# Causal mask and row maximum subtraction of the self attention on GpSimd, cross softmax woven into the self attention on VectorE

### Which function is being tuned?

```python
# attention: every token attends over its own 16 heads (the head axis is the "sequence")
scores = jnp.einsum('...hqd,...hkd->...hqk', qb, kb) / jnp.sqrt(d)      # 16 x 16 per token, d = 16
mask = jnp.tril(jnp.ones((16, 16)))
scores = jnp.where(mask == 0, -1e9, scores)
w = jax.nn.softmax(scores, axis=-1)
ob = jnp.einsum('...hqk,...hvd->...hqd', w, vb)   # k and v are summed apart: sum(w) * sum(v)

x = _layernorm(x + self_attention(x))
x = _layernorm(x + cross_attention(x, ctx_2048))  # int8 fake-quantised q and output projections,
                                                  # softmax over the 64 context rows, 16 heads
x = _layernorm(x + moe(x))                        # 16 experts, top 4 of 2 groups, shared expert
```

### What does the change do?

The mask and the subtraction move to GpSimd. GpSimd's order in a turn is now: the products of quads 3 and 2, the mask of tile a, the products of quad 0, the subtraction of tile a, the products of quad 1. VectorE keeps the row maximum. The cross softmax (`c_max`, `c_prob`), which stood in the last weave, behind `attn`, now goes step by step with the cross mix and the self attention, ahead of the latter. The semaphores are the same; the first raw reduction waits for the earlier tile's subtraction.

```diff
--- before.py
+++ after.py
@@ -899,23 +899,42 @@
                 pool.wait_ge(veps_done, t.n + 1)
                 g.tensor_tensor(rstd_[:], veps_[:], neg_half[:], ALU.pow).then_inc(rstd_done, 1)
 
-            def self_products(t):
+            def self_products(t, quads):
 
 
                 pool.wait_ge(S["qk_sb"], t.n + 1)
                 free(pool, S["raw_ready"], t.n - 1)
                 q, k = (qk[:, t.slot, n * DIM:(n + 1) * DIM].rearrange("p (h d) -> p h d", d=HEAD_D) for n in range(2))
-                for r in range(QUADS):
+                for r in quads:
                     m = 4 * (r + 1)
                     shape = [P, 4, m, HEAD_D]
                     last = g.tensor_tensor(products(t, r), q[:, 4 * r:4 * r + 4].unsqueeze(2).broadcast_to(shape),
                                            k[:, 0:m].unsqueeze(1).broadcast_to(shape), ALU.mult)
-                last.then_inc(S["qk_prod"], 1)
+                return last
+
+            def causal_mask(t):
+                pool.wait_ge(S["raw_ready"], t.n + 1)
+                g.tensor_tensor(raw_diagonal, raw_diagonal, causal[:].unsqueeze(1).broadcast_to([P, QUADS, 4, 4]), ALU.add)\
+                    .then_inc(S["masked_ready"], 1)
+
+            def shift_scores(t):
+                pool.wait_ge(S["max_ready"], t.n + 1)
+                free(pool, S["exp_self"], t.n)
+                g.tensor_tensor(shifted[:], raw, row_max[:].unsqueeze(2).broadcast_to([P, HEADS, HEADS]),
+                                ALU.subtract).then_inc(S["shift_ready"], 1)
 
             def emit(t, i):
                 a_, c, d = t.later(-1), t.later(-3), t.later(-4)
                 if live(i, 0):
-                    self_products(t)
+                    self_products(t, (3, 2))
+                if live(i, 1):
+                    causal_mask(a_)
+                if live(i, 0):
+                    self_products(t, (0,))
+                if live(i, 1):
+                    shift_scores(a_)
+                if live(i, 0):
+                    self_products(t, (1,)).then_inc(S["qk_prod"], 1)
                 if live(i, 1):
 
                     pool.wait_ge(S["k_t_sb"], a_.n + 1)
@@ -1084,22 +1103,16 @@
                 yield
 
             def self_scores(t, quads):
+                free(dve, S["shift_ready"], t.n)
                 for r in quads:
                     last = v.tensor_reduce(raw[:, 4 * r:4 * r + 4, 0:4 * (r + 1)], products(t, r), axis=X, op=ALU.add)
                 return last
 
             def self_softmax(t):
                 n = t.n + 1
-                dve.wait_ge(S["raw_ready"], n)
-                v.tensor_tensor(raw_diagonal, raw_diagonal, causal[:].unsqueeze(1).broadcast_to([P, QUADS, 4, 4]), ALU.add)\
-                    .then_inc(S["masked_ready"], 1)
-                yield
                 dve.wait_ge(S["masked_ready"], n)
                 v.tensor_reduce(row_max[:], raw, axis=X, op=ALU.max).then_inc(S["max_ready"], 1)
                 yield
-                dve.wait_ge(S["max_ready"], n)
-                v.tensor_tensor(shifted[:], raw, row_max[:].unsqueeze(2).broadcast_to([P, HEADS, HEADS]),
-                                ALU.subtract).then_inc(S["shift_ready"], 1)
                 yield
 
             def self_mix(t):
@@ -1287,8 +1300,8 @@
                 those((cross_query, b, 2), (router_max, d, 4))
                 if live(i, 1):
                     self_scores(a_, range(QUADS - 1, QUADS)).then_inc(S["raw_ready"], 1)
-                those((self_attend, a_, 1), (cross_mix, c, 3))
-                those((cross_softmax, b, 2), (router, d, 4), (self_out, a_, 1), (cross_out, c, 3))
+                those((cross_mix, c, 3), (cross_softmax, b, 2), (self_attend, a_, 1))
+                those((router, d, 4), (self_out, a_, 1), (cross_out, c, 3))
                 if i == LAST - 2:
                     choices(0, i - 4)
```

### What did one profiled run look like?

How to read it: one execution, slowest core, us unless ns; L and a number is a source line. 1 busy time by engine, 2 the same in 40 slices (tenths; PEclk the granted TensorE clock), 3 DMA queues, 4 the chain that set the end, 5 groups by cost and what they waited for, 6 DMA issues and landing times.

```text
span 1376.3 us, 25317 instructions
## 1 busy us (share of the span) xinstructions
PE 1037.6 (75%) x6008; PEld 725.5 (53%) x6009; DVE 937.4 (68%) x2735; ACT 457.4 (33%) x1219; POOL 663.1 (48%) x885
## 2 busy tenths in 40 slices
PE   3687777787778777877568888779999999999000
PEld 2354454555455545555346655557777777776000
DVE  4688788887888888888562222246666666666797
ACT  1355455554555554545211111122222222222000
POOL 5645555654565456544146676633333333333222
PEclk9798898888888888888679999979999999999555
DMA  3154511111111111120013333333333333332886
GB/s 96 59 170 145 132 66 56 43 66 62 42 61 66 62 43 59 66 76 27 27 59 133 132 136 134 123 90 105 108 101 108 106 103 108 101 108 89 268 275 193
DMA packets 89980, 137.83 MB, mean 100 GB/s; under 512 B 12330, under 2 KB 71853, under 8 KB 89606
## 3 DMA queue, kind: packets, MB, share of 16 engines
q1 hardware_dynamic: 72286, 97.08, 23.0%
q0 software_dynamic: 13056, 36.19, 7.1%
q10 hardware_dynamic: 4608, 4.20, 0.9%
HBM read 69.20 MB, written 68.22 MB: 100 GB/s over the span
## 4 chain that ended last, share of the span: by engine, by line
PE 40%; DVE 23%; issue 19%; POOL 12%; ACT 3%; DMA 2%; POOLq 1%; DVEq 0%; SPq 0%
PE ps_a L677 9%; POOL sorted_rows L961 7%; PE ps_qkv L668 6%; PE ps_score L668 6%; DVE raw L1088 6%; PE ps_a L580 4%; PE ps_c L546 4%; DVE shifted L1101 3%; PE ps_kv L604 3%; PE ps_c L612 2%; DMA xt_in<-in_x_t 2%; PE ps_a L540 1%; PE ps_qkv L453 1%; POOL rstd L900 1%; DVE raw L1094 1%
## 5 line engine op out<-in xcount | busy, mean ns | idle before, releaser
L975 POOL DMA_INDIRECT result_rows<-prod,result_row x144 | 138.2, 959 | 235.7 <-DVE prod L1372 223.8
L911 POOL TENSOR_TENSOR prod<-qk 128x256 f32<-128x256 f32 (+3 forms) x128 | 192.5, 1536 | 20.8 <-ACT qk L703 18.4
L961 POOL DMA_INDIRECT sorted_rows<-k_blk,pos_in x128 | 123.8, 967 | 60.9 <-issue 32.1
L677 PE MATMUL ps_a<-w,c_prob_t 88*128 x576 | 148.2, 379 | 0.6 <-DVE c_prob_t L1347 0.6
L703 ACT ACTIVATE k_blk<-ps_kv 128x256 f32<-128x256 f32 x176 | 67.6, 384 | 219.7 <-PE ps_kv L604 219.6
L677 PEld LDWEIGHTS ps_a<-w,c_prob_t 88*128 88x128 f32 x576 | 108.8, 189 | 39.3 <-issue 4.4
L898 POOL TENSOR_TENSOR veps<-mv,eps 128x1 f32<-128x1 f32 x64 | 12.2, 191 | 241.4 <-DVE mv L1134 220.4
L1347 DVE COPY c_prob_t<-ps_c 88x256 f32<-88x256 f32 (+1 forms) x176 | 82.5, 469 | 50.2 <-PE ps_c L612 48.8
L1088 DVE TENSOR_REDUCE raw<-prod 128x16 f32<-128x256 f32 (+3 forms) x128 | 98.2, 809 | 14.4 <-POOL prod L911 11.1
L604 PE MATMUL ps_kv<-ident,k_blk 128*128 128x128 f32 x352 | 71.1, 283 | 48.7 <-DMA k_blk<-x_rows 25.4
L540 PE MATMUL ps_a<-ident,attn 128*128 128x128 f32 x64 | 19.6, 404 | 109.6 <-DVE attn L1119 109.6
(11 more groups left out here) (211 smaller groups left out, 2400.8 us busy)
## 6 DMA issues: line engine op xcount, KB each, us to landing
sorted_rows<-zeros SPq DMA_DIRECT2D x32, 594.0 KB, 3.1
k_blk<-sorted_rows SPq DMA_DIRECT2D x144, 132.0 KB
k_blk<-result_rows SPq DMA_DIRECT2D x32, 512.0 KB, 4.7
w<-in_w SPq DMA_DIRECT2D x3, 2816.0 KB
xt_in<-in_x_t SPq DMA_DIRECT2D x32, 128.0 KB, 2.4
ctx_in<-in_ctx_t SPq DMA_DIRECT2D x32, 128.0 KB, 2.4
x_in<-in_x SPq DMA_DIRECT2D x32, 128.0 KB, 2.0
x_rows<-x SPq DMA_DIRECT2D x32, 128.0 KB, 2.8
```

What stands on the lines that cost most here:

```text
L677: last = mm(ps_a[:, 0:DIM], hidden_t[:, (c - 1) % 2, j], w2[:, j, bass.ds(e_before * DIM, DIM)], start=(j == 0), stop=(j == 1))
L911: last = g.tensor_tensor(products(t, r), q[:, 4 * r:4 * r + 4].unsqueeze(2).broadcast_to(shape), k[:, 0:m].unsqueeze(1).broadcast_to(shape ...
L961: g.indirect_dma_start(out=sorted_dram, out_offset=bass.IndirectOffsetOnAxis(ap=pos_in[:, k, j:j + 1], axis=0), in_=row_in[:, k], in_offse ...
L975: g.indirect_dma_start(out=result_dram, out_offset=bass.IndirectOffsetOnAxis(ap=result_row[:, k:k + 1], axis=0), in_=down[:, k], in_offset ...
```

### How long did it take before?

| | |
|---|---|
| device time | 1380.68 us, median of 3 (1378.88 to 1382.16) |
| profiled execution | span 1376.3 us |
| VectorE (DVE) | 937.4 us busy, 68% |
| TensorE (PE) | 1037.6 us busy, 75% |
| GpSimd (POOL) | 663.1 us busy, 48% |
| ScalarE (ACT) | 457.4 us busy, 33% |
| GpSimd products of a tile, means of the four quads | 0.73, 1.27, 1.81 and 2.34 us |
| mask on VectorE (line 1094), mean | 0.77 us |
| mix2 on VectorE (line 1171, 256 elements), mean | 0.42 us |
| x1_bp on GpSimd (line 938, 256 elements), mean | 0.73 us |

### What was predicted before the run?

VectorE, in order, with a dependence through TensorE was taken to set the turn through attn's end. Attn 1.3 to 2.6 us late over about 31 turns adds 40 to 80 us: 1457 us, range 1420 to 1476.

### Faster or slower?

The edit cost 6.3% of the run time.

The changed kernel takes 1467.06 us (median of 4 runs, 1464.36 to 1471.15) against 1380.97 us (1378.88 to 1382.16): 1.0633 times the time before, 95% interval 1.0618 to 1.0649, so 6.3% slower. The forecast was 1457 us, range 1420 to 1476. A run more than 1.5% above the fastest of its kernel is counted slow and left out of the ratios; here that is one run alone, 1498.89 us of the kernel with only the weave changed.

A forecast was written before the change was run, and what follows sets the result against it.

The forecast's parts named there:

- The end of attn sets the turn: In the 32-tile loop, the residual waits 1.08 us for attn's product, so moving attn's end moves the 19.8 us turn.
- VectorE waits for the cross scores: Ahead of attn: cross scores end at 407.48, the last raw reduction at 405.78, so VectorE idles some 1.5 us.
- 2.4 us of cross softmax moved ahead of attn: Cross row maximum (1.21 us) and cross subtraction (1.22 us), which filled the wait for TensorE, now come ahead of attn.
- prob_sum waits for k_blk: Ahead of attn: GpSimd builds k_blk until 413.15, prob_sum waits, and attn ends near 413.9, 2.6 us late.
- the likelier case: prob_sum blocked by GpSimd's k_blk until 413.15: attn 2.6 us late a turn, instead of 1.3.
- the sum: Attn's end: 407.5, plus 2.4 cross softmax, plus 2.75 small operations, gives 412.65; near 413.9 with prob_sum waiting.
- The mask and the subtraction were mostly waiting on VectorE: Mask (0.77 us) and subtraction (1.79 us) leave VectorE; most was no work, as 256 elements otherwise take 0.42 us.
- the ends of the loop: Outside the steady turns: the prediction counted only about 31 turns at 1.3 to 2.6 us, nothing for the drain.
- The other side: Early cross scores, prob_sum between two GpSimd instructions: turn 0.3 us shorter, 1371 us; chance of faster 0.05.

### Why was the prediction right?

The main cause of the 86 us is the cross softmax placed ahead of the self attention's steps in VectorE's order. With GpSimd's k_blk held back until attn is done, moving the cross softmax behind attn and nothing else was worth 80 us (1421.8 to 1341.4). With k_blk where it was, putting the whole weave back, the order of cross mix and self attention included, gave back 66 us (1467.1 to 1401.0). The second cause is that VectorE's prob_sum, a product of 16 elements, cannot run beside k_blk: with k_blk moved behind attn alone, the changed kernel took 1421.8 us, 45 less, and prob_sum 0.17 us instead of 1.37. Against both stands a gain of 37 us, which shows only when the two others are gone (1341.4 us against 1378.4 for the kernel before, run beside it). It holds what taking the mask and the subtraction off VectorE gives, and more: of the 1.09 us by which the turn is shorter, 0.39 us are prob_sum, which k_blk blocked in the kernel before too (0.56 us there), and the cross mix had been moved ahead of the self attention as well. How the 37 us divide among these was not run. The three differences, -37, 80 and 45 us, lead from the kernel before to the changed one through the kernels between, so they add up to the measured 86 us by themselves, but for the 2.6 us between the two medians of the kernel before.

Point by point:

- **The end of attn sets the turn.** The prediction read this from a self attention residual that waits 1.08 us for TensorE's product of attn, and from a sum in which nothing behind attn gets shorter. It held: ahead of attn the turn grew by 2.50 us (5.65 to 8.15 from the last raw reduction), and the three stretches behind attn together went from 14.29 to 14.28 us.
- **VectorE waits for the cross scores.** With c_max ahead of the self attention, the forecast was 1.5 us of idle time a turn; measured were 1.81 in one turn and 2.1 in the mean (35.0 us in 17 turns).
- **2.4 us of cross softmax moved ahead of attn.** The prediction said that they had filled the wait of the residual for TensorE; that wait is now 3.3 us of idle time instead of 1.1. c_max took 1.23 and c_prob 1.21 us, as before.
- **prob_sum waits for k_blk.** The prediction took this as the likelier case: attn 2.6 us late instead of 1.3. GpSimd's subtraction (0.62 us, 0.73 assumed) and k_blk (1.89, 2.08 assumed) were a little shorter than forecast; k_blk ended 7.3 us after the last raw reduction and prob_sum with it. Attn ended 7.92 us after that reduction in one turn, where the sum said 8.1. The prediction counted from 411.32 as the end of attn in the kernel before; that is the start of the instruction behind it, and attn itself ended at 411.40, which changes little.
- **The mask and the subtraction were mostly waiting on VectorE.** The kernel before shows it by itself: in the last turn, when GpSimd has no products left, the same subtraction takes 0.41 us instead of 1.79.

```profile
644.35 0.41 DVE L1101 TENSOR_TENSOR shifted<-raw,row_max 128x256 f32<-128x256 f32 x1
```

- **Not in the sum: the ends of the loop.** The prediction multiplied one turn by 31 and put the drain at nothing. The drain added 7 us of its own; in it a cross mix stood behind a c_max that idled 4.52 us for its scores, and with the weave put back the drain was as before but for 0.3 us. The first four turns lost 14.8 us, 3.7 each instead of 2.5 (in the first of them prob_sum took 1.88 us), so that the 31 turns together lost 82 us, where 31 times 2.6 is 81. That likelier case by itself gives 1461 us; the forecast of 1457 lay below it, between the two cases. The drain's 7 us and the 4 us of this step account for the 10 us between 1457 and 1467.
- **The other side.** It was said that the change could gain if the scores came early and prob_sum slipped between two GpSimd instructions. Neither happened. With the softmax late and k_blk behind attn the turn was 1.09 us shorter than before (19.93 to 18.84), 0.39 us of it by prob_sum, where the prediction gave 0.3 us to its case.

What was not foreseen is how the parts act on each other. The change to GpSimd's work is a loss of 22 us when the cross softmax stays late (1401.0 us), and yet the weave without it is dearer than both together (1.0761 times the kernel before, against 1.0633). Without it the mask falls behind c_max and meets k_blk itself: up to 2.00 us in the turns in which k_blk wins, 0.21 or 0.22 in the others.

TensorE's clock is no part of it to speak of. In the turn of either kernel it is granted at half (0.5, 1.2 GHz) after the stretch in which TensorE idles ahead of the product of attn. Two windows of the kernel before, then one of the changed kernel, around an attn that ends at 422.03 (window, its length, busy us of PE, PEld, DVE, ACT, POOL, then granted clock, DMA share and GB/s):

```profile
408.00:412.00 4.00, 0.55 (x3) 0.55 (x4) 3.83 (x10) 2.07 (x7) 2.77 (x2) 0.77 0.00 0
412.00:416.00 4.00, 3.95 (x12) 2.74 (x11) 2.36 (x5) 3.03 (x7) 0.00 (x0) 0.50 0.00 0
```

```profile
421.00:425.00 4.00, 2.87 (x8) 2.04 (x9) 1.34 (x5) 2.14 (x5) 0.41 (x1) 0.50 0.00 0
```

From attn to resid, where VectorE waits for products made at this clock, it took 3.50 us before and 3.61 after, and the rest of the turn behind resid is not longer either.

### What carries over to other kernels?

Before work is woven earlier into an in-order engine, ask what it waits for and what stands behind it: a step that waits 2 us for another engine stalls every stage behind it, while in its old place it may have filled a wait at no cost. When work moves to GpSimd, redraw the times of its other instructions and look which VectorE operations with operands in SBUF now fall beside them; a short operation on the critical path can cost as much as the GpSimd instruction beside it (2.00 us for 64 elements here). Where the blocking instruction has slack, as k_blk had (7 us of idle time behind it), one wait can hold it back until the short one is through: it was worth 45 us here by itself, and 60 us with the softmax late, there together with one swap in the weave.

### What did the runs show of the hardware?

VectorE operations with both operands in SBUF that began while a long GpSimd instruction ran were held until that one ended. prob_sum, 16 elements, took 1.37 us beside k_blk, ended 0.04 us behind it, and took 0.17 us without; the mask, 64 elements, took up to 2.00 us or 0.21; the subtraction, 256 elements, took 1.79 us in the kernel before, where it ended 0.28 us behind a product of GpSimd, and 0.41 us with GpSimd idle at its start. c_prob, whose scores lie in PSUM, took 1.21 us where it overlapped GpSimd's products and 1.21 us in the drain with GpSimd idle. The raw reduction of 1024 elements, with one input, took 1.21 us in both cases too. The Trainium skill, page "SBUF — State Buffer", section "Who interferes with whom", says that a VectorE instruction with two SBUF inputs contends with a GpSimd instruction that reads SBUF, and that the one that issues second is blocked until the first is done. The trace agrees: prob_sum, which came second, took 1.37 us beside k_blk.

Not expected by me: a tensor_scalar with a single tensor input is blocked as well. With k_blk behind attn, the router's score took 1.90 us where it started 0.03 us behind k_blk and 0.23 us where it started 0.05 us ahead. The router's penalty of 4 elements took 0.65 us beside GpSimd in the turns of both kernels and 0.17 us in the drain. The same section of the Trainium skill says that a tensor_scalar can enter a two-port mode and then contends with GpSimd; the 1.90 us agree, though no run here shows the mode itself.

Where both start at nearly the same moment it is a race: with the weave alone the mask took 2.00 us in a turn in which it and k_blk began within 0.01 us of each other, and 0.21 us where it began 0.02 us ahead. That kernel's runs also lie further apart, 15 us (1476.50 to 1491.95) even without the longest, than those of any other here (at most 7). That the race is what spreads them was not tested.
